# Weights laid out by kind, in each half's own order, and x rows two and two in a layer-norm, recurrence and mixed-adapter kernel

## The diff under test

The 12 weight transfers become 12 equal positions in DRAM and in SBUF, each contiguous: a "kv" position holds a Wk and a Wv block, an "r" position two Wr blocks. Each half has its own order of positions, and the host gives each core the array in its half's order. `FIRST` keeps the order that all cores had. `SECOND` has all eight kv first and then the four r. The gates of chunk 1's x tiles are now positions: for `FIRST` they name the same blocks as before (kv 2, 3, 4, 5, 5), for `SECOND` kv 1, 2, 3, 4, 5 in place of kv 2, 3, 4, 5, 5. Tiles 2 and 3 of x are issued once tile 0 has landed.

```diff
-FIRST = Half(0, 5, 3, 6, [2, 3, 4, 5, 5], list(range(12, 38, 2)) + [44, 52, 60], [32, 36],
+KV = [("kv", eb) for eb in range(NB)]
+R = [("r", i) for i in range(NB // 2)]
+FIRST = Half(0, 5, 3, 6, KV[0:3] + R[0:1] + KV[3:4] + R[1:2] + KV[4:6] + R[2:3] + KV[6:8] + R[3:4],
+             [2, 4, 6, 7, 7], list(range(12, 38, 2)) + [44, 52, 60], [32, 36],
              [(m, ob) for m in range(3) for ob in range(NB)], first_rest())
-SECOND = Half(5, 3, 3, 2, [2, 3, 4, 5, 5],
+SECOND = Half(5, 3, 3, 2, KV + R, [1, 2, 3, 4, 5],
...
             for eb in range(NB):
                 n = NB * c + eb
+                kv = half.kv_pos(eb)
                 if n >= 2:
                     if c == 0:
-                        e.wait_ge(q_w[eb], 16)
+                        e.wait_ge(q_w[kv], 16)
...
                 if m >= 0:
+                    r = half.r_pos(eb // 2)
                     if m == 0 and eb % 2 == 0:
-                        e.wait_ge(q_wr[eb // 2], 16)
+                        e.wait_ge(q_w[r], 16)
...
-    def load_kv(e, eb):
-        e.dma_start(out=w_kvr[:, eb * W_EB: eb * W_EB + 2 * D],
-                    in_=d_w[eb, :, 0:2 * D]).then_inc(q_w[eb], 16)
-
-    def load_r(e, i):
-        e.dma_start(
-            out=w_kvr[:].rearrange("p (b c) -> p b c", c=W_EB)
-            [:, 2 * i:2 * i + 2, 2 * D:W_EB],
-            in_=d_w[2 * i:2 * i + 2, :, 2 * D:W_EB].rearrange("b p c -> p b c")
-        ).then_inc(q_wr[i], 16)
+    def load_w(e, i):
+        e.dma_start(out=w_kvr[:, i * W_POS:(i + 1) * W_POS], in_=d_w[i]).then_inc(q_w[i], 16)
...
-        load_kv(e, 0)
+        load_w(e, 0)
         scale_and_shift(e, 0)
-        load_kv(e, 1)
+        load_w(e, 1)
         scale_and_shift(e, 1)
-        load_kv(e, 2)
+        load_w(e, 2)
         scale_and_shift(e, 2)
-        load_r(e, 0)
+        load_w(e, 3)
         scale_and_shift(e, 3)
-        load_kv(e, 3)
-        load_r(e, 1)
-        load_kv(e, 4)
-        load_kv(e, 5)
-        load_r(e, 2)
-        load_kv(e, 6)
-        load_kv(e, 7)
-        load_r(e, 3)
+        for i in range(4, N_W):
+            load_w(e, i)
...
-            for t in range(TPC):
-                load_rows(e, t, t)
+            load_rows(e, 0, 0)
+            load_rows(e, 1, 1)
+            e.wait_ge(q_x[0], 16)
+            load_rows(e, 2, 2)
+            load_rows(e, 3, 3)
             either(e, sync_program)
```

More of the change, by code:

```diff
@@ L35, with __init__ @@
 N_CST = 122
-W_EB = 3 * D
+N_W = NB + NB // 2
+W_POS = 2 * D
 class Half:
-    def __init__(self, n_warm, n_main, lead, ring_from, x_after, mix_slots, wo_slots, ahead, rest):
+    def __init__(self, n_warm, n_main, lead, ring_from, weights, x_after, mix_slots,
+                 wo_slots, ahead, rest):
         self.n_warm = n_warm
@@ L51, in __init__ @@
         self.ring_from = ring_from
+        self.weights = weights
         self.x_after = x_after
@@ L57, in __init__, with kv_pos, r_pos @@
         self.n_rest = len(rest)
+    def kv_pos(self, eb):
+        return self.weights.index(("kv", eb))
+    def r_pos(self, i):
+        return self.weights.index(("r", i))
     def cols(self, m):
@@ L141, in build_program @@
     d_xt = nc.dram_tensor("xt", [D, TOK], F32, kind="ExternalInput").ap()
-    d_w = nc.dram_tensor("w", [NB, P, W_EB], F32, kind="ExternalInput").ap()
+    d_w = nc.dram_tensor("w", [N_W, P, W_POS], F32, kind="ExternalInput").ap()
     d_wo = nc.dram_tensor("wo", [2, P, 4 * D], F32, kind="ExternalInput").ap()
@@ L150, in build_program @@
     sb = lambda name, shape, dt: es.enter_context(nc.sbuf_tensor(name, shape, dt))
-    w_kvr = sb("w_kvr", [P, NB * W_EB], BF16)
+    w_kvr = sb("w_kvr", [P, N_W * W_POS], BF16)
     w_o = sb("w_o", [P, NB * D], BF16)
@@ L195, in build_program @@
     q_x = [sem(f"q_x{i}") for i in range(N_ROWS)]
-    q_w = [sem(f"q_w{i}") for i in range(NB)]
-    q_wr = [sem(f"q_wr{i}") for i in range(NB // 2)]
+    q_w = [sem(f"q_w{i}") for i in range(N_W)]
     q_wo = [sem(f"q_wo{i}") for i in range(2)]
@@ L315, in tensor_program @@
         e.wait_ge(q_w[1], 16)
-        product(pk[1], w_kvr, W_EB, rows, 0, HC)
+        product(pk[1], w_kvr, W_POS, rows, 0, HC)
         transposes(3, head_bank[3], last_head_bank)
-        product(pv[1], w_kvr, W_EB + D, rows, 0, HC)
+        product(pv[1], w_kvr, W_POS + D, rows, 0, HC)
         e.wait_ge(a_head, 1)
@@ L322, in tensor_program @@
         product(pv[0], w_kvr, D, rows, HC, CH).then_inc(t_v, 1)
-        product(pk[1], w_kvr, W_EB, rows, HC, CH).then_inc(t_k, 1)
-        product(pv[1], w_kvr, W_EB + D, rows, HC, CH).then_inc(t_v, 1)
+        product(pk[1], w_kvr, W_POS, rows, HC, CH).then_inc(t_k, 1)
+        product(pv[1], w_kvr, W_POS + D, rows, HC, CH).then_inc(t_v, 1)
         for c in range(half.n_chunk):
@@ L334, in tensor_program @@
                 n = NB * c + eb
+                kv = half.kv_pos(eb)
                 if n >= 2:
                     if c == 0:
-                        e.wait_ge(q_w[eb], 16)
+                        e.wait_ge(q_w[kv], 16)
                     e.wait_ge(a_k, n - 1)
-                    product(pk[n % 2], w_kvr, eb * W_EB, rows).then_inc(t_k, 1)
+                    product(pk[n % 2], w_kvr, kv * W_POS, rows).then_inc(t_k, 1)
                     if n == LATE:
@@ L342, in tensor_program @@
                     e.wait_ge(v_kv, n - 1)
-                    product(pv[n % 2], w_kvr, eb * W_EB + D, rows).then_inc(t_v, 1)
+                    product(pv[n % 2], w_kvr, kv * W_POS + D, rows).then_inc(t_v, 1)
                 if m >= 0:
+                    r = half.r_pos(eb // 2)
                     if m == 0 and eb % 2 == 0:
-                        e.wait_ge(q_wr[eb // 2], 16)
+                        e.wait_ge(q_w[r], 16)
                     if NB * m + eb >= 2:
                         e.wait_ge(a_r, NB * m + eb - 1)
-                    product(pr[n % 2], w_kvr, eb * W_EB + 2 * D, rows).then_inc(t_r, 1)
+                    product(pr[n % 2], w_kvr, r * W_POS + eb % 2 * D, rows).then_inc(t_r, 1)
                 t = tile_at(n, half.tiles())
@@ L791, in blocks @@
         return w.reshape(NB, P, NB, P).transpose(0, 3, 2, 1).reshape(NB, P, D)
-    w = np.ascontiguousarray(np.concatenate(
-        [blocks(L0_attn_Wk), blocks(L0_attn_Wv), blocks(L0_attn_Wr)], axis=2))
+    wk, wv, wr = blocks(L0_attn_Wk), blocks(L0_attn_Wv), blocks(L0_attn_Wr)
+    part = {("kv", eb): np.concatenate([wk[eb], wv[eb]], axis=1) for eb in range(NB)}
+    part.update({("r", i): np.concatenate([wr[2 * i], wr[2 * i + 1]], axis=1)
+                 for i in range(NB // 2)})
+    w = [np.ascontiguousarray(np.stack([part[name] for name in half.weights]))
+         for half in (FIRST, SECOND)]
     wo = np.ascontiguousarray(
@@ L822 @@
         xt = np.zeros((D, TOK), np.float32)
-        part = x[b, 0:TOK] if h == 0 else x[b, TOK:SEQ]
-        xt[:, TOK - part.shape[0]:] = part.T
-        in_maps.append({"x": np.ascontiguousarray(x[b]), "xt": xt, "w": w, "wo": wo,
+        own = x[b, 0:TOK] if h == 0 else x[b, TOK:SEQ]
+        xt[:, TOK - own.shape[0]:] = own.T
+        in_maps.append({"x": np.ascontiguousarray(x[b]), "xt": xt, "w": w[h], "wo": wo,
                         "wsel": wsel, "cst": cst, "identb": identb})
```

## What the kernel has to compute

```python
xn = _layernorm(x)                                   # over the last axis
# recurrent branch
k, v = xn @ Wk.T, xn @ Wv.T
r = sigmoid(xn @ Wr.T)
decay, eu = exp(-exp(time_decay)), exp(time_first)
kv = k * v
# scan over the sequence, per channel: wkv = state + eu*kv_t ; state = decay*state + kv_t
s = (r * wkv) @ Wo.T
# adapter branch: 8 of 32 matrices, mixed by weights
g = silu(xn @ einsum('k,kod->od', weights, W[ids]).T + weights @ b[ids])
out = x + s * g
```

## Baseline

| what | value |
|---|---|
| median of 3 runs | 399.2 us |
| profiled execution, its own time | 398.89 us |
| its span, slowest core (core 3) | 397.2 us |
| spans of the odd cores 1, 3, 5, 7 | 395.5, 397.2, 397.0, 396.8 us |
| spans of the even cores 0, 2, 4, 6 | 388.6, 391.4, 389.6, 389.3 us |
| core 3, TensorE matmul busy | 374.1 us (94% of the span) |
| core 3, VectorE / ScalarE / GpSimd busy | 254.7 / 128.8 / 66.2 us |
| one weight transfer (512 KB as written), issue to landing, median | 16.2 us |
| one tile of x (512 KB) into `outr` | 8.0 us |

### One profiled run, no edit

How to read it: one execution, slowest core, us unless ns; L and a number is a source line. 1 busy time by engine, 2 the same in 40 slices (tenths; PEclk the granted TensorE clock), 3 DMA queues, 4 the chain that set the end, 5 groups by cost and what they waited for, 6 DMA issues and landing times.

```text
span 397.2 us, 6318 instructions; the slowest of 8 cores (388.6 to 397.2 us)
## 1 busy us (share of the span) xinstructions
PE 374.1 (94%) x1894; PEld 170.3 (43%) x1894; DVE 254.7 (64%) x428; ACT 128.8 (32%) x177; POOL 66.2 (17%) x131
## 2 busy tenths in 40 slices
PE   3794979999999999999999999999999999999995
PEld 1461434444444444444444444444444444444443
DVE  2553478887787777777887777766666533444433
ACT  1431335344343353353334333332122322221121
POOL 1541133231231131232122111200100000000000
PEclk9998889999999999999999999999999999999999
DMA  6999995998879788979929517795910154444522
GB/s 191 189 187 184 203 253 155 215 210 153 175 177 185 132 190 185 165 163 189 174 75 166 106 26 134 130 234 141 175 40 1 40 155 149 154 139 160 158 82 87
DMA packets 35834, 59.84 MB, mean 151 GB/s; under 512 B 21072, under 2 KB 21328, under 8 KB 33488
## 3 DMA queue, kind: packets, MB, share of 16 engines
q0 software_dynamic: 4832, 25.17, 36.9%
q1 hardware_dynamic: 11664, 29.37, 23.2%
q10 hardware_dynamic: 19296, 4.82, 8.5%
HBM read 73.50 MB, written 6.29 MB: 201 GB/s over the span
## 4 chain that ended last, share of the span: by engine, by line
PE 86%; DMA 9%; POOL 2%; DVE 1%; issue 1%; ACT 0%; DVEq 0%; POOLq 0%; ACTq 0%
PE pv L281 35%; PE pk L281 26%; PE pk L377 10%; PE pr L281 10%; DMA w_kvr<-w 8%; PE pm L294 2%; DMA outr<-x 1%; PE pt L275 1%; DVE s_st L407 1%; POOL w_kvr L693 1%; POOL s_rstd L681 0%; POOL w_kvr L689 0%; ACT xn L550 0%; DVE y_sb L532 0%; POOL s_nmr L684 0%
## 5 line engine op out<-in xcount | busy, mean ns | idle before, releaser
L281 PE MATMUL pk<-xnt,w_kvr 128*128 128x512 bf16 (+1 forms) x528 | 123.8, 378 | 9.4 <-DMA w_kvr<-w 9.4
L281 PE MATMUL pv<-xnt,w_kvr 128*128 128x512 bf16 (+1 forms) x528 | 122.8, 376 | 0.0
L471 DVE TENSOR_TENSOR_SCAN y_sb<-s_dec,carry,kv_sb 128x512 f32<-128x512 f32 x64 | 82.2, 1285 | 5.5 <-DVE kv_sb L464 0.5
L281 PEld LDWEIGHTS pk<-xnt,w_kvr 128*128 128x128 bf16 x528 | 50.0, 98 | 72.2 <-issue 20.5
L281 PEld LDWEIGHTS pv<-xnt,w_kvr 128*128 128x128 bf16 x528 | 52.1, 99 | 60.4 <-issue 3.1
L464 DVE TENSOR_TENSOR kv_sb<-k_sb,pv 128x512 f32<-128x512 f32 x64 | 44.0, 687 | 40.7 <-PE pv L281 39.0
L581 ACT COPY k_sb<-pk 128x512 f32<-128x512 f32 x64 | 37.5, 586 | 91.3 <-PE pk L281 88.3
L377 PE MATMUL pk<-xnt,w_m 128*128 128x512 bf16 x192 | 45.4, 379 | 0.0
L281 PE MATMUL pr<-xnt,w_kvr 128*128 128x512 bf16 x192 | 45.4, 379 | 0.0
L281 PE MATMUL pv<-outr,w_o 128*128 128x512 bf16 (+1 forms) x192 | 44.5, 375 | 0.0
L613 ACT ACTIVATE k_sb<-pk,s_bias 128x512 f32<-128x512 f32 x24 | 16.5, 688 | 62.4 <-PE pk L377 62.4
(11 more groups left out here) (56 smaller groups left out, 184.1 us busy)
## 6 DMA issues: line engine op xcount, KB each, us to landing
wst<-wsel POOLq DMA_DIRECT2D x16, 1024.0 KB, 9.5
outr<-x SPq DMA_DIRECT2D x20, 512.0 KB, 8.0
w_kvr<-w POOLq DMA_DIRECT2D x12, 512.0 KB, 16.2
xbuf<-x SPq DMA_DIRECT2D x12, 512.0 KB, 8.5
xbuf<-xt SPq DMA_DIRECT2D x24, 256.0 KB, 3.2
yt<-kv_sb SPq DMA_DIRECT2D x12, 256.0 KB, 2.2
yt<-y_sb SPq DMA_DIRECT2D x11, 256.0 KB, 2.2
w_o<-wo POOLq DMA_DIRECT2D x2, 1024.0 KB, 14.0
```

The source lines that it names most:

```text
L281: mm = e.matmul(bank[:, lo:hi], weights[:, base + db * P: base + (db + 1) * P], moving[:, db * CH + lo: db * CH + hi], start=(db == 0), st ...
L471: e.tensor_tensor_scan(out=y_sb[n % 2][:, 1:1 + CH], data0=s_dec[:, eb:eb + 1].broadcast_to((P, CH)), data1=kv_sb[n % 2][:], initial=carry ...
```

## Timing with the edit

New time over old: 1.061, so slower.

The changed kernel takes 424.0 us in the median of 4 executions. The ratio to the kernel before is 1.061 (95% interval 1.052 to 1.070): slower, where a gain of 7 us was forecast.

A forecast was written before the change was run, and what follows sets the result against it. The slowest core sets the end: odd cores fall from 397.2 us to 385 to 388, leaving even cores slowest at about 390.5. Adding 1.7 us of timed value over span gives 392.2 us, range 389.5 to 396.0.

The forecast's parts named there:

- the waits for weights go away: Odd cores, chunk 0: Wk/Wv blocks arrive when due, removing about 9 us of waits and 3 us of slow products.
- an odd core keeps what it wins in chunk 0: Odd cores, whole span: about 385 us after the savings, 385 to 388 with perhaps 2 us lost to earlier x rows.
- the slow outcome: Opening and chunk 1: late x rows hold first transposes 8 us or more, Wr transfers collide; 401 us, chance 0.03.
- the even cores: Even cores, whole span: order and gates kept, Wr waits of 3.1 us stay; they become slowest at about 390.5 us.
- the pairs: Opening x rows issued two and two: little for even cores, whose first TensorE work waits 13.1 us for VectorE on core 2.

## Looking back

### Why the prediction was wrong

**The main cause.** With the eight Wk/Wv transfers first and the four Wr last, TensorE on the odd cores gets through chunk 0 without waiting, and reaches chunk 2's preparation sooner, by 8.3 us on the slowest core. There ScalarE issues the first DMA transposes of x while the last Wr transfer is still under way, with the first 1 MB adapter load issued directly behind it in the same queue. The Wr transfer slows the first tile, and the tile all but stops when the adapter load starts (10 to 17 packets in the second microsecond after that): the first tile's 1,000 packets took 21.7 to 25.9 us where they took 1.2 to 2.2 us before. The issue of the next transpose held ScalarE for 28.2 us, and TensorE waited 27.1 us for it on the slowest core. The evidence is four runs, all of which keep the new layout. Holding the first transpose until the last weights had landed brought 424.0 us down to 397.5 us; doing chunk 2's transposes on TensorE brought 393.3 us, where the kernel before took 397.9 us beside them; the new order and layout alone, without the other two parts of the change, took 1.036 times the time of before (interval 1.032 to 1.039); and with Wr issued one transfer at a time later, the first tiles went through in 1.2 to 1.5 us, with the transposes and adapter loads as early as in the changed kernel.

**Right: the waits for weights go away.** The prediction removed some 9 us of waiting for Wk/Wv blocks on an odd core. The wait fell from 8.6 to 0.4 us on the slowest core, and the first transpose was issued at 54.5 instead of 62.8 us.

**Wrong: that an odd core keeps what it wins in chunk 0.** The step that failed put odd cores at 385 to 388 us; they took 404.3 to 420.7 us. It took everything behind chunk 0 as fixed and only moved it forward. The sum had no term for what a core that arrives sooner meets there: a DMA transpose that used to be issued 1 to 2 us after the last packet of the weights, with nothing else of GpSimd's loads under way. On core 5 the account is: 8.3 us won up to the first transpose, and a span 23.7 us longer (420.7 against 397.0), so 32.0 us lost behind it. Of these TensorE was idle for 27.0 us (32.3 in place of 5.3), which the 27.1 us of waiting for ScalarE account for, and busy for 5.0 us longer (333.9 in place of 328.9), as products run at half clock after the waits (3.57 us where one at full clock takes 1.89). The estimate of 385 to 388 us came close for an odd core without the collision: with chunk 2's transposes on TensorE odd cores took 386.5 to 391.5 us, and with Wr issued one transfer at a time later two of them took 387.0 and 388.5 us.

**Wrong: the slow outcome.** The prediction named a slow outcome of 401 us, with a chance of 0.03 for anything slower by over 2%, from late x rows 2 and 3 and Wr transfers colliding with chunk 1. Late x rows play no part: with the rows issued four at once as before, the kernel still took 423.4 us. The Wr transfers did collide, but with the transposes for chunk 2, and the program came out 25 us above the kernel before, not 2. The trace before showed the ground for it: on core 5 the last packet of the weights started at 61.2 us and the first transpose was issued at 62.8.

**Half right: the even cores.** They keep their order and were forecast at about 390.5 us, with little from the pairs. They took 387.0 to 388.4 us, so they were never near the end of the program; with the rows four at once again they took 388.0 to 391.1 us. So issuing the x rows two and two is worth about 2 us there, where the prediction gave it 1 us at most (390.5 for the longest, which had taken 391.4).

**A rule that bears on it.** A tile's packets passed in 1.2 to 2.2 us beside x rows alone, and in some 22 us beside a weight transfer with an adapter load behind it. The Trainium skill, "DMA: Bandwidth & Descriptors", in its section "Rules for kernel authors", says, in a row on transposing streams that corrupt each other's data, that a transpose next to ordinary DMAs needs nothing. Taken as a rule on time, that would leave no part of this loss; there these traces differ from it, and the measurement decides. In its section "Queues, rings and completion order" the same page says that each DMA engine takes turns between its queues, a packet at a time. Turn-taking alone isn't shown to explain the loss: from 65 to 68 us on the slowest core the transposes' queue used 34.0% of the 16 DMA engines' time for 36 packets, some 0.45 us each, where in the kernel before it used 49.9% for 1,054, some 0.02 us each (estimates worked out from these shares).

**What stays open.** Why the packets become slow inside the DMA engines isn't shown; the traces show only which queues were active, and when. The kernel with only the odd cores' x gates put back, and Wr still last, took 394.7 us in its one execution; its last Wr packets started 0.9 us ahead to 0.3 us behind the first transpose packet, so its margin is narrow. What the layout alone costs or gives wasn't separated from the order on odd cores; with the old order and both other parts, cores 1 and 3 took 405.2 and 400.9 us in a single execution. A transposed tile took 10.0 and 9.2 us of packets there, with no weights under way; why is unexplained.

### What to carry to other kernels

When a change makes an engine reach a later stage sooner, look up what that stage issues and what is then still in the queues. A gap of 1 to 2 us between the end of one transfer and the issue of the next may be all that keeps them apart, and the busy shares of the engines didn't show it here. A DMA issued by an engine that also empties TensorE's banks can put that engine behind the DMA queue: here an issue that normally takes 1.3 us took 28 us and stopped TensorE. Two ways out were measured here: hold the first transpose until the transfers are in (397.5 us), or do these tiles on TensorE (393.3 us). Moving the transfers past the sensitive stage wasn't enough (1.004 times before), as one of them met a transpose and an adapter load later on; keeping both away from it is a suggestion that no run tested.

### What the runs showed of the hardware

- A DMA transpose of 128 x 1024 bf16 needed 1.2 to 2.2 us of packets next to x rows alone, 1.7 to 2.9 us inside a 1 MB adapter load that had begun some 5 us earlier, 5 to 10 us next to a 512 KB weight load, and 19 to 26 us next to a weight load with a 1 MB load directly behind. The cost jumps within 2 us of overlap: none to 2 weight packets gave 2.6 to 3.2 us, 13 to 48 gave 10.6 to 25.3 us.
- In ten traces, each of the 21 transposed tiles of which over 500 of the 1,056 packets were to go when a 1 MB load of GpSimd's queue started took 9.9 to 26.3 us.
- While it lasts, everything slows: 48 GB/s from 80 to 90 us on core 5, an adapter load took 36.5 us to land against at most 16.0 us on that core before, an x-row tile 36.5 us against 13.9, and single packets of GpSimd's queue, 0.6 us in the median, took up to 17 us.
- The second transpose's issue held its engine, ScalarE, for 28.2 us (1.3 us when the queue is free). It ended at 89.4 us, when all packets of the first tile and 236 of its own had started.
- With two x tiles in flight at the start instead of four, TensorE's first instruction on the even cores came at 9.8 to 10.6 us instead of 13.1 to 13.8 (against the same kernel with four at once), with nothing but "issue" or VectorE's own late start in front of it. The two kernels differ in nothing but these loads; how they delay a first instruction isn't shown.
- TensorE's granted clock fell to 0.50, its lower level of 1.2 GHz, while it did nothing for 20.7 us, and the first product after that took 3.57 us. The Trainium skill, "TensorE: Matmul & The Clock Gate", in its section on the HAM clock gate (Part 1), says that the throttled state is the default and activity releases it; this trace agrees (0.50 from 80 to 90 us with TensorE idle, and products of 1.89 us again from 109 us, after it had worked).
